# Sixteen gather buffers for the expert layer, and the sigmoid attention's rounding one slot earlier

**Profile.** One profiled execution on the slowest core, in us unless ns is written; L12 is line 12 of the kernel. 1 busy time (PEld: TensorE's weight loads), 2 busy tenths in 40 slices (PEclk: granted clock), 3 DMA queues, 4 the chain that ended last, 5 costly groups with the idle time before them and its releaser, 6 DMA issues.

```text
span 1552.5 us, 32356 instructions
## 1 busy us (share of the span) xinstructions
PE 1281.7 (83%) x11776; PEld 1023.8 (66%) x11776; DVE 961.0 (62%) x2545; ACT 745.8 (48%) x1338; POOL 600.9 (39%) x945
## 2 busy tenths in 40 slices
PE   4899999995099379999998664888859999998887
PEld 3566666664099256777776453666639999996576
DVE  3577777745368466778877295344325666665766
ACT  1355656633044145656665353776644555553332
POOL 0144444432724663555554332676541011002433
PEclk8699999965589668999999687998779999999989
DMA  7200000000122210000000000000000000000001
GB/s 266 90 1 2 1 1 1 2 1 9 48 71 73 95 28 1 2 1 2 2 2 2 1 1 1 1 2 2 1 1 2 1 1 2 1 2 1 1 21 35
DMA packets 32685, 30.24 MB, mean 19 GB/s; under 512 B 4673, under 2 KB 29329, under 8 KB 31889
## 3 DMA queue, kind: packets, MB, share of 16 engines
q1 hardware_dynamic: 30480, 23.98, 5.0%
q0 software_dynamic: 2048, 4.20, 0.9%
HBM read 17.95 MB, written 10.22 MB: 18 GB/s over the span
## 4 chain that ended last, share of the span: by engine, by line
PE 65%; DVE 11%; issue 9%; POOL 7%; ACT 5%; DMA 1%; SPq 0%; POOLq 0%; DVEq 0%; ACTq 0%
PE O L1660 8%; PE S L378 7%; PE A L332 4%; PE O L442 4%; PE O L2138 3%; PE S L1642 2%; PE A L354 2%; PE S L1644 2%; PE S L1643 2%; PE S L368 2%; POOL rstd L177 2%; PE A L355 2%; PE O L446 2%; PE S L873 2%; PE A L852 2%
## 5 line engine op out<-in xcount | busy, mean ns | idle before, releaser
L237 POOL TENSOR_SCALAR_AFFINE_SELECT probs<-probs 128x512 f32<-128x512 f32 (+1 forms) x192 | 151.2, 788 | 381.1 <-ACT probs L583 381.1
L583 ACT ACTIVATE probs<-S 128x1024 f32<-128x1024 f32 x192 | 196.9, 1026 | 164.8 <-PE S L378 164.6
L693 DVE TENSOR_REDUCE nm<-S 128x4 f32<-128x1024 f32 x128 | 156.3, 1221 | 67.2 <-PE S L378 65.8
L1728 ACT ACTIVATE probs<-S,eb 128x256 f32<-128x256 f32 x256 | 107.7, 473 | 118.2 <-PE S L1644 118.2
L173 POOL TENSOR_TENSOR ve<-mv,eps 128x2 f32<-128x2 f32 x112 | 22.1, 197 | 352.6 <-DVE mv L165 352.6
L1660 PE MATMUL O<-ew,probs 128*128 128x128 f32 x1024 | 138.5, 278 | 0.3 <-ACT probs L1728 0.2
L1660 PEld LDWEIGHTS O<-ew,probs 128*128 128x128 f32 x1024 | 125.7, 192 | 5.2 <-ACT probs L1728 3.6
L952 ACT ACTIVATE probs<-S 128x1024 f32<-128x1024 f32 x96 | 96.5, 1035 | 35.7 <-PE S L873 35.4
L378 PEld LDWEIGHTS S<-KS,QS 32*128 32x128 f32 x1024 | 74.9, 193 | 58.5 <-issue 58.5
L378 PE MATMUL S<-KS,QS 32*128 32x256 f32 (+1 forms) x1024 | 111.4, 317 | 0.0
L1875 DVE SCALAR_TENSOR_TENSOR probs<-O,sc,probs 128x128 f32<-128x128 f32 x224 | 68.3, 347 | 63.6 <-PE O L1660 58.8
(11 more groups left out here) (380 smaller groups left out, 3294.4 us busy)
## 6 DMA issues: line engine op xcount, KB each, us to landing
ew<-in_w SPq DMA_DIRECT2D x2, 2048.0 KB
moe_rows<-zeros SPq DMA_DIRECT2D x1, 2944.0 KB, 11.8
probs<-moe_rows SPq DMA_DIRECT2D x23, 128.0 KB, 2.5
ew<-in_w SPq DMA_DIRECT2D x2, 1024.0 KB
out<-X SPq DMA_DIRECT2D x16, 128.0 KB, 1.8
moe_made<-ctx_sb SPq DMA_DIRECT2D x12, 128.0 KB, 1.8
moe_made<-ctxT SPq DMA_DIRECT2D x11, 128.0 KB, 1.8
probs<-in_spread SPq DMA_DIRECT2D x1, 1024.0 KB, 5.1
```

Source lines behind the costliest of these rows:

```text
L237: pool.affine_select(block, block, [[0, heads], [1, P]], ALU.is_ge, 0.0, base=0, channel_multiplier=-1)\
L583: act.activation(c.probs[:, n].rearrange("p b g l -> p b (g l)"), c.S[:, 1], ACT.Exp, scale=self.scale)\
L693: dve.tensor_reduce(c.nm[:, 1, 2 * pr:2 * pr + 2, 2 * u:2 * u + 2], c.S[:, 0].rearrange("p b (g k) -> p b g k", g=2), AX.X, ALU.max, negat ...
L1728: act.activation(w["h"][:, x % 2, j], c.S[:, x % 2, bank, col:col + L], ACT.Relu, bias=w["b1"][:, x * self.NJ + j:x * self.NJ + j + 1]).th ...
```

**Old kernel.**

| what | value |
|---|---|
| median of three runs | 1564.92 us (1563.13 to 1578.79) |
| profiled execution, its own time | 1554.45 us |
| span of the profiled execution | 1552.5 us |
| TensorE busy | 1281.7 us (83%) |
| VectorE busy | 961.0 us (62%) |
| ScalarE busy | 745.8 us (48%) |
| GpSimd busy | 600.9 us (39%) |
| 520 to 560 us: granted TensorE clock | 0.54 |
| 560 to 605 us: granted TensorE clock | 0.70 |
| 605 to 890 us: granted TensorE clock | 0.96 |
| 980 to 1150 us: granted TensorE clock | 0.87 |

**Reference program.**

```python
x = layernorm(x + L0_attn(x))      # softmax attention with rotary positions
x = layernorm(x + L0_ffn(x))       # 8 experts, the last of the two chosen sets the row
x = layernorm(x + L1_attn(x))      # softmax attention, keys and values from a latent of 32
x = layernorm(x + L1_ffn(x))
x = layernorm(x + L2_attn(x))      # sigmoid attention
x = layernorm(x + L2_ffn(x))       # 8 experts, two of them summed
x = layernorm(x + L3_attn(x))      # linear attention
x = layernorm(x + L3_ffn(x))

def L2_attn(x):
    Q, K, V = x_h * sign(bv_q), x_h * sign(bv_k), x_h * sign(bv_v)
    attn = where(causal, sigmoid(4 * SCALE * einsum('bqhd,bkhd->bhqk', Q, K)), 0)
    return einsum('bhqk,bkhd->bqhd', attn, V)
```

**Modification.** The gathers land in sixteen buffers (the room of the later expert layer's weights, which are therefore loaded once the last sum is done) in place of four; there are eight semaphores for them in place of four. Which slot is gathered, summed, scaled and written in which part (k, j) of the latent attention is now given by four tables; six parts of the work become twelve. In the sigmoid attention `round_hi`, `round_lo` and `values` move from (k, 0) for slot k + 1 to (k - 1, 5) for the same slot, ahead of the last sigmoid of that step; the transposes move from j = 5 to j = 4, the query stack from j = 1 to j = 0, and it waits for the first half of the low part alone.

```diff
@@ class Routed
-    FED = ((0, 1), (1, 2), (2, 4), (4, 8), (8, 12), (12, 16))
+    FED = ((0, 1), (1, 2), (2, 4), (4, 6), (6, 8), (8, 10), (10, 12), (12, 14), (14, 16))
+    GATHERS = {(-4, 0): (0, 1), (-3, 0): (2,), (-3, 3): (3, 4), (-2, 0): (5,), (-2, 3): (6, 7), (-1, 0): (8,), (-1, 3): (9,),
+               (-1, 5): (10, 11), (0, 5): (12,), (1, 5): (13,), (2, 5): (14,), (3, 5): (15,)}
+    SCALES = {(-4, 0): 0, (-3, 0): 1, (-3, 3): 2, (-2, 3): 3, (-1, 3): 4, (0, 2): 5, (1, 2): 6, (3, 2): 7, (5, 2): 8}
+    SUMS = {(-4, 0): (0, 1), (-3, 0): (2,), (-3, 3): (3, 4), (-2, 0): (5,), (-2, 3): (6, 7), (-1, 0): (8,), (-1, 3): (9,),
+            (0, 3): (10, 11), (1, 4): (12,), (2, 4): (13,), (3, 4): (14,), (4, 4): (15,)}
+    WRITES = {(-4, 0): (0,), (-3, 3): (1,), (-3, 5): (2, 3), (-2, 5): (4, 5), (-1, 5): (6, 7), (0, 5): (8, 9), (1, 5): (10, 11),
+              (3, 5): (12, 13), (5, 5): (14, 15)}
...
-        for q in range(4):
-            self.gather(pool, q)
-        self.scales(pool, 0)
-        self.scales(pool, 1)
...
-        if q >= 4:
-            pool.wait_ge(e["res"].sem, e["res"].at(q - 4))
+        if q >= 8:
+            pool.wait_ge(e["res"].sem, e["res"].at(q - 8))
         for t in range(T):
-            pool.indirect_dma_start(w["yt"][:, q % 4, t, :], None, self.made,
+            pool.indirect_dma_start(self.z(T * q + t), None, self.made,
...
-    def pool_gathers(self, pool, step):
-
-        for q in range(4 * step + 4, 4 * step + 8):
+    def pool_feed(self, pool, k, j):
+
+        for q in self.GATHERS.get((k, j), ()):
             self.gather(pool, q)
-        self.scales(pool, step + 2)
...
+        if (k, j) in self.SCALES:
+            self.scales(pool, self.SCALES[k, j])
@@ SoftAttention.pool (act and dve alike: one call ahead of the loop, one at the end of each part)
+        if self.experts_first:
+            self.experts_first.pool_feed(pool, self.first - 1, 0)
         for k in range(self.first, self.last + 1):
             for j in range(6):
...
-                if j == 0 and self.experts_first and k < 0:
-                    self.experts_first.pool_gathers(pool, k + 3)
...
+                if self.experts_first:
+                    self.experts_first.pool_feed(pool, k, j)
@@ SigmoidAttention.pe
             if j == 0:
-                pe.wait_ge(e["lo"].sem, e["lo"].at(s))
+                pe.wait_ge(e["lo"].sem, e["lo"].at(s, 1))
...
             else:
+                pe.wait_ge(e["lo"].sem, e["lo"].at(s))
                 pe.wait_ge(e["qs"].sem, e["qs"].at(s))
...
-                if j == 1 and self.live(k + 1):
+                if j == 0 and self.live(k + 1):
                     stack(k + 1, 0)
...
-                if j == 5:
-                    if self.live(k):
-                        weighted(k, 0)
-                    if self.live(k + 2):
-                        x_transposes(k + 2)
+                if j == 4 and self.live(k + 2):
+                    x_transposes(k + 2)
+                if j == 5 and self.live(k):
+                    weighted(k, 0)
@@ SigmoidAttention.act
-                if j == 0 and self.live(k + 1):
-                    round_hi(k + 1)
...
                 if j == 5 and self.live(k + 1):
                     k_copy(k + 1)
+                if j == 5 and self.live(k + 2):
+                    round_hi(k + 2)
                 if self.live(k):
                     weights(k, j)
@@ SigmoidAttention.dve
-                if j == 0 and self.live(k + 1):
-                    round_lo(k + 1)
-                    values(k + 1)
+                if j == 5 and self.live(k + 2):
+                    round_lo(k + 2)
+                    values(k + 2)
@@ build, sync
+            gathered = phases[1][1].e["res"]
+            sp.wait_ge(gathered.sem, gathered.at(B - 1))
             for dst, src in loads["moe2"]:
```

More of the change, by code:

```diff
@@ L272, in pool @@
                     norm(k - 1)
-            if self.experts_first and k < 0:
-                self.experts_first.pool_feed(pool, k + 3)
+                if self.experts_first:
+                    self.experts_first.pool_feed(pool, k, j)
     def pe(self, pe):
@@ L596, in ctx_copy @@
             act.copy(c.ctxT[:], c.O[:, 1, 0:L]).then_inc(e["ctxt"].sem, 1)
+        if self.experts_first:
+            self.experts_first.act_feed(act, self.first - 1, 0)
         for k in range(self.first, self.last + 1):
@@ L627, in act @@
                     self.experts_after.act_exponentials(act, 0)
-                if self.experts_first and j == 5 and -3 <= k <= 0:
-                    self.experts_first.act_feed(act, k + 4)
+                if self.experts_first:
+                    self.experts_first.act_feed(act, k, j)
                 if self.experts_after and k == B:
@@ L744, in dve @@
         fold()
+        if self.experts_first:
+            self.experts_first.dve_feed(dve, self.first - 1, 0)
         for k in range(self.first, self.last + 1):
@@ L774, in dve @@
                     self.experts_after.dve_early(dve, j if k == B - 1 else 6 + j)
[L775 to L778, removed]
+                if self.experts_first:
+                    self.experts_first.dve_feed(dve, k, j)
 class SigmoidAttention:
@@ L1927, in __init__ @@
         self.NT = (B * L + NE * (self.SLOTS - 1)) // self.SLOTS
-        self.e = c.events(**{"res": 1, "bn": 2, "mv": 2, "ve": 2, "rstd": 1, "nmr": 1, "x": 2})
+        per = {"res": 1, "bn": 2, "mv": 2, "ve": 2, "rstd": 1, "nmr": 1, "x": 2}
+        own = c.events(**{f"{name}_{k}": n for k, n in per.items()})
+        self.e = {k: own[f"{name}_{k}"] for k in per}
         names = ("xt_ps", "xt", "lg", "gate", "ex", "rank_ps", "za", "scat", "tx_ps", "hi", "lo", "whi", "wlo",
-                 "w2c", "h_ps", "ha", "hd", "y_ps", "yg", "out0", "out1", "got0", "got1", "got2", "got3")
-        self.s = {n: c.sem(f"{name}_{n}") for n in names + tuple(f"in{k}" for k in range(self.ROWS_AHEAD))}
+                 "w2c", "h_ps", "ha", "hd", "y_ps", "yg", "out0", "out1")
+        self.s = {n: c.sem(f"{name}_{n}") for n in names + tuple(f"in{k}" for k in range(self.ROWS_AHEAD)) + tuple(f"got{k}" for k in range(8))}
         nc = c.nc
@@ L1984, in pool @@
         pool.wait_ge(s["out1"], 16 * (self.NT // 2))
-        for q in range(4):
-            self.gather(pool, q)
-        self.scales(pool, 0)
-        self.scales(pool, 1)
     def gather(self, pool, q):
         s, w, e = self.s, self.w, self.e
-        if q >= 4:
-            pool.wait_ge(e["res"].sem, e["res"].at(q - 4))
+        if q >= 8:
+            pool.wait_ge(e["res"].sem, e["res"].at(q - 8))
         for t in range(T):
-            pool.indirect_dma_start(w["yt"][:, q % 4, t, :], None, self.made,
+            pool.indirect_dma_start(self.z(T * q + t), None, self.made,
                                     bass.IndirectOffsetOnAxis(w["sli"][:, 2 * q + t:2 * q + t + 1], 0))\
-                .then_inc(s[f"got{q % 4}"], 16)
+                .then_inc(s[f"got{q % 8}"], 16)
     def scales(self, pool, g):
@@ L2010, in scales @@
         pool.tensor_tensor(w["nmr"][:, at], w["minus"][:, at], w["rstds"][:, at], ALU.mult).then_inc(e["nmr"].sem, count)
-    def pool_gathers(self, pool, step):
-        for q in range(4 * step + 4, 4 * step + 8):
+    def pool_feed(self, pool, k, j):
+        for q in self.GATHERS.get((k, j), ()):
             self.gather(pool, q)
-        self.scales(pool, step + 2)
-    def pool_feed(self, pool, step):
-        if step == 2:
-            self.scales(pool, 5)
+        if (k, j) in self.SCALES:
+            self.scales(pool, self.SCALES[k, j])
     def sync(self, sp):
@@ L2207, in act @@
             relu(j)
-        self.rows_write(act, 0)
-        self.rows_write(act, 1)
     def rows_write(self, act, q):
@@ L2217, in rows_write, with act_feed @@
                            scale=w["rstds"][:, n:n + 1]).then_inc(e["x"].sem, 1)
-    def act_feed(self, act, step):
-        first, last = self.FED[step + 1]
-        for q in range(first, last):
+    def act_feed(self, act, k, j):
+        for q in self.WRITES.get((k, j), ()):
             self.rows_write(act, q)
@@ L2430, in dve @@
         finish(self.NT - 1)
-        self.sums(dve, 0)
-        self.sums(dve, 1)
     def sums(self, dve, q):
         c, s, w, e = self.c, self.s, self.w, self.e
-        dve.wait_ge(s[f"got{q % 4}"], 32 * (q // 4 + 1))
-        dve.tensor_tensor(c.X[:, q], c.X[:, q], w["yt"][:, q % 4], ALU.add).then_inc(e["res"].sem, 1)
+        dve.wait_ge(s[f"got{q % 8}"], 32 * (q // 8 + 1))
+        dve.tensor_tensor(c.X[:, q], c.X[:, q], w["z"][q // (B // 2)][:, q % (B // 2)], ALU.add).then_inc(e["res"].sem, 1)
         for t in range(T):
@@ L2443, in sums, with dve_feed @@
             dve.bn_aggr(w["mvs"][:, 2 * q + t, :], w["stat"][:, 2 * q + t, :]).then_inc(e["mv"].sem, 1)
-    def dve_feed(self, dve, step):
-        for q in range(*((2, 4), (4, 8), (8, 12), (12, 16))[step]):
+    def dve_feed(self, dve, k, j):
+        for q in self.SUMS.get((k, j), ()):
```

(2 more changed lines are left out.)

**After the run.** Run time went down by 2.8%.

The changed kernel takes 1521.34 us (median of four runs, 1515.46 to 1526.61), the kernel before 1568.24 us beside it (1563.13 to 1578.79): a ratio of 0.9721, 95% interval 0.9678 to 0.9765. The two profiled executions differ by less: 1554.45 and 1526.61 us, spans 1552.5 and 1524.9 us. The ratios in this document use only executions within 1.5% of the fastest of their kernel; since one later execution of the kernel before took 1539.47 us (the other twelve 1554 to 1579 us), the medians of all executions stand beside them.

A forecast was written before the change was run, and what follows sets the result against it. GpSimd's gathers, issued one after another, were taken to bound the latent attention's start, and a loop over the engines each sigmoid step. Gains of 5 and 16 us summed to 21: 1564.9 to about 1544 us, likeliest between 1532 and 1557 us.

The forecast's parts named there:

- The gathers: Start of the latent attention: twelve fewer gathers ahead bring the second slot's latent rows about 12 us earlier, 5 us kept.
- the waits that the forecast blamed for the loss: Latent attention: VectorE's sums for slots 6, 7 and 9 wait for gathers issued behind the same step's latent rows.
- The sigmoid loop: Sigmoid attention: a loop over the engines bounds each 10.10 us step; 1.0 us off each of 16 steps, 16 us.
- The place that was looked at: Sigmoid step, key copy to query stack: rounding about 0.9 us earlier, waiting for half the low part another 0.4 us.
- give some of it back: Sigmoid step: 8.8 us were all kept, but ScalarE's sigmoids, nearly back to back, return some; 1.0 us per step taken.
- The step that failed: Sigmoid attention: the 10.10 us step from 1004.25 to 1014.35 stood for each of 16 steps, 1.0 us gained in each.
- The sum: Whole kernel: 5 us from the gathers and 16 us from the sigmoid attention, 21 us, 1564.9 to about 1544 us.

**Why the gain was twice the forecast.**

By the ratio of its runs the kernel became 44 us faster, not 21, and the main cause is TensorE's clock in the sigmoid attention, which the forecast left out. The two traces lie 27.6 us apart, and fifteen steps of the sigmoid attention hold 24.4 of it: 169.4 us before the change, 145.0 after. With the order of before and eight filler products of constants in TensorE's pause they took 153.9 us, so about 15.5 us come from keeping the clock up, without any of the change, and 8.9 us from the shorter step. The remaining 3.2 us lie outside these steps, 3.7 gained ahead of them and 0.5 lost behind.

The timed runs give the clock more. The kernel before took 1571.1 us (median of thirteen runs made beside the experiments), the filled kernel 1537.18 us, the new sigmoid order alone 1528.01 us and both parts together 1521.34 us: 34 us for the clock, 9 for the loop, 7 for the gathers. These add up to 50 us because each is counted from the kernel named before it, and the runs of one kernel spread over 7 to 40 us, so each term is known to a few us at best. Against 1554.14 us, the median of the three shortest of the thirteen, the filled kernel gains 17 us, about what its trace shows.

- **The gathers: right in size, and in mechanism as far as seen.** The forecast was that twelve fewer gathers ahead of the second slot's latent rows would bring them about 12 us forward, with 5 us kept. The rows start 11.4 us earlier (544.60 for 555.99), and 5.8 us are left at the last key copy of that stage; the six traces, each counted from its first gather, give about 6 us. The run with the new gathers alone took 1563.75 us, 7 us under the kernel before, within the spread of both. Of the waits that the forecast blamed for the loss, VectorE stood idle for 6.18 us before the sum of slot 6 and for 3.57 us before that of slot 9, each time for a gather, and some of the full steps with fed work became 18.5 us where they had been 18.23. Most of the loss is early: at the first key copy of the stage 7.2 of the 11.4 us were left (555.48 before, 548.30 after), and how much each wait took was not tried.
- **The sigmoid loop: mis-sized, 9 us instead of 16.** The forecast took 1.0 us from each of 16 steps. At the full clock the step went from 10.10 to 9.53 us, 0.57 in each of 15 steps, 8.6 us. The place that was looked at gave all it promised: the query stack starts 2.40 us behind the key copy instead of 3.72. The forecast expected ScalarE to give some of it back; GpSimd did, whose row writes of the norm (1.81 us) stand ahead of the causal mask that the weighted sums wait for. With the norm moved behind that mask the step fell to 9.05 us, in one run.
- **The step that failed: one step at the full clock was taken for all.** The sum priced the loop by one step, from 1004.25 to 1014.35 us, 10.10 us long, and put the slower steps, and so what a steadier clock would give back, at nothing. From 1054.75 us on, steps of the same kernel took 11.7 to 13.2 us, and the fifteen averaged 11.3. The order is the same there; the granted clock was 0.67 between 1072 and 1092 us. The granted clock of 0.87 over 980 to 1150 us, in the table ahead of the forecast, was the sign that the step was not typical. In a slow step the stack, the scores and the weighted sums that follow the pause run at half the pace for some 6 us (0.21 us from one product of the stack to the next, 0.11 at the full clock), which makes the step about 3 us longer. What the runs showed in place of the missing term is the 15.5 us of the filled kernel's trace and the 34 us of its median.

This is a slow step of the kernel before, TensorE's lines and one of ScalarE in the timeline:

```profile
1071.50 0.39 PE L852 MATMUL A<-hi,spread 128*128 128x256 f32 x1 [1.14 <-DVE lo L981]
...
1072.67 0.41 PE L852 MATMUL A<-hi,spread 128*128 128x256 f32 x1
1072.89 0.41 PE L853 MATMUL A<-lo,spread 128*128 128x256 f32 x1
...
1074.39 1.02 ACT L952 ACTIVATE probs<-S 128x1024 f32<-128x1024 f32 x1 [2.02 <-PE S L873]
...
1078.72 0.28 PE L852 MATMUL A<-hi,spread 128*128 128x256 f32 x1
```

TensorE pauses for 1.14 us until the low part is there, then works at half pace until about 1078.7 us, where the products come at 0.12 us again; after the next pause, which ends at 1084.69, they come at 0.11 us until about 1085.5 and then at half pace once more. ScalarE waits 2.02 us for scores. The Trainium skill, in "TensorE: Matmul & The Clock Gate", section "A second HAM failure mode: psum-queue depth-cycling", tells of a kernel whose short pauses between groups of matmuls make the clock swing between its two levels. By that rule filling the pause should end the swing, and the traces agree: at 19.2 of 20 us busy with the filler, and at 18.1 with the new order, the granted clock was 1.00, where the kernel before had 16.9 of 20 in the steps before its clock fell.

How many steps are slow differs between executions: six in the trace of before, ten in that of the new gathers alone, which has the same sigmoid order. The mean granted clock on record for each timed run of before goes with its time: 0.867 in the longest (1578.63 us), 0.897 in the shortest (1539.47 us). By an estimate from the trace of before, its 1554.45 us without the 16.8 us by which its six slow steps exceed 10.10 us would be 1537.7 us, close to that shortest run and to the filled kernel's median. That the other runs of before differ by their slow steps is argued, not shown, as they have no trace. What sets off the first slow step was not found: the steps ahead of it have the same pauses. Which of the moves, the earlier rounding, the earlier transposes or the stack's wait for half the low part, keeps the clock up was not tried.

**What to carry to other kernels.**

Before a loop's step is taken from one place of a trace, look at the granted clock over the whole loop and at several steps; where it is below 1.0, price the slow steps too. A pause of TensorE that recurs in every step can cost more than its length, as here: shortening it, or filling it with products that nobody reads, may be worth more than the shorter chain. When one wait of a loop is taken away, look at every engine's list for work that stands ahead of what the next wait needs; here the norm's place in GpSimd's list took back 0.48 us of the 1.32 us by which the stack had come forward. Where executions of one kernel differ by several us, count from a mark just ahead of the change in each trace.

**What was not expected of the hardware.**

Pauses of at most 1.14 us in a 10.10 us step, with TensorE busy for 16.9 of 20 us, were followed by a granted clock of 0.67 and steps of 13.2 us; eight products of constants in each step, 1.22 us of work, kept the granted clock at 1.00 and took the median from 1571.1 to 1537.18 us. The same loop did not fall to the lower clock at the same place in each execution: with the old sigmoid order six of fifteen steps were slow in one trace and ten in another. At the end of the latent attention (835 to 880 us), where its steps drain, the granted clock was 0.85 in the trace before and 0.71 in the trace after, but this does not follow the gathers: it was 0.84 with the new gathers alone and 0.70 with the old gathers and the new sigmoid order.
